# A chunk's VectorE work moved to the ends of six steps, a block's small operations to three steps

## What was changed

A chunk's work on VectorE, which stood partly at the start of a step (`chunk_pairs`) and partly at its end (`chunk_sums`), is one function at the end of the step, in stages 3, 4, 5, 7, 8 and 9 (before: 3, 4, 5, 7 and 8, with two parts in stage 7). The stages of ScalarE and SyncE behind it move on by one step. A block's work, before in stages 5 and 6, is in stages 5, 9 and 24; the two products of the sums move from the first part to the second. The statistics are stored at stage 25 and loaded at stage 4 of the block's first chunk, apart from the chunk's data. A block starts every 30 steps instead of 31, its first chunk 22 steps behind it instead of 12. The ring of difference tiles has 3 places instead of 2. The scales' setting moves to two steps later, behind the step's main work.

```diff
-XR, HR, YR, OR, RR, DR = 7, 4, 3, 2, 3, 2
+XR, HR, YR, OR, RR, DR = 7, 4, 3, 2, 3, 3
-BASE0, BASE_LEAD = 16, 12
+BASE0, BASE_LEAD = 16, 22
-BLOCK_STEPS = 31
+BLOCK_STEPS = 30
@@ load_chunk: sync
-            sp.wait_ge(b_stored, 48 * (j + 1))
+            sp.wait_ge(b_stored, 48 * j + 32)
...
+        def load_stats(j):
+            sp.wait_ge(b_stored, 48 * (j + 1))
+            if j:
+                sp.wait_ge(c_chosen, j * NW)
...
-                if stage_of(BASE_AT, t, 7) is not None:
-                    store_stats(BASE_AT[t - 7])
-                if chunk_at(t, 10) is not None:
-                    store_chunk(chunk_at(t, 10))
+                if stage_of(BASE_AT, t, 25) is not None:
+                    store_stats(BASE_AT[t - 25])
+                if chunk_at(t, 11) is not None:
+                    store_chunk(chunk_at(t, 11))
...
+                if chunk_at(t, 4) is not None and chunk_at(t, 4) % NW == 0:
+                    load_stats(chunk_at(t, 4) // NW)
@@ scalar
-                if chunk_at(t, 8) is not None:
-                    k = chunk_at(t, 8)
+                if chunk_at(t, 9) is not None:
+                    k = chunk_at(t, 9)
                     act.wait_ge(c_err, k + 1)
...
-                if chunk_at(t, 9) is not None:
-                    k = chunk_at(t, 9)
+                if chunk_at(t, 10) is not None:
+                    k = chunk_at(t, 10)
                     act.wait_ge(c_chosen, k + 1)
@@ vector
         def base_sums(j):
...
-            tt(base_link, pb[:, 0:2, :, :], ab[:, :, :, :], ab[:, :, :, :], ALU.mult)
-            tt(base_link, pb[:, 2, :, :], ab[:, 0, :, :], ab[:, 1, :, :], ALU.mult)
             for ch in range(2):
                 sums(base_link, lb[:, ch, :], ab[:, ch])
                 sums(base_link, HI[:, ch, :], ab[:, ch], ALU.max)
                 sums(base_link, LO[:, ch, :], ab[:, ch], ALU.min)
+
+        def base_spreads():
...
+            tt(base_link, pb[:, 0:2, :, :], ab[:, :, :, :], ab[:, :, :, :], ALU.mult)
+            tt(base_link, pb[:, 2, :, :], ab[:, 0, :, :], ab[:, 1, :, :], ALU.mult)
             for i in range(3):
                 sums(base_link, SQ[:, i, :], pb[:, i])
-
-        def base_small(j):
...
             tt(b, HI, HI, LO, ALU.subtract)
...
+
+        def base_inverse():
...
             tt(b, U, CC[:, 0, :], CC[:, 1, :], ALU.mult)
...
-        def chunk_pairs(t):
+        def chunk_work(t):
+            if chunk_at(t, 3) is not None:
...
+            if chunk_at(t, 4) is not None:
...
             if chunk_at(t, 5) is not None:
...
-
-        def chunk_sums(t):
...
-            if chunk_at(t, 7) is not None:
-                k = chunk_at(t, 7)
+            if chunk_at(t, 8) is not None:
+                k = chunk_at(t, 8)
                 ts(link, cp[:, 0, :, :], cp[:, 0, :, :], MAGIC, MAGIC, ALU.add, ALU.subtract)
...
-            if chunk_at(t, 8) is not None:
-                k = chunk_at(t, 8)
+            if chunk_at(t, 9) is not None:
+                k = chunk_at(t, 9)
                 dve.wait_ge(c_err2, k + 1)
...
                 if u >= 0:
                     diff_of(STEPS[u])
-                chunk_pairs(t)
-                if flag is None and t == GUESS + LAG + 3:
...
+                if flag is None and t == GUESS + LAG + 5:
+                    dve.wait_ge(guessed, 1)
...
                 if stage_of(BASE_AT, t, 5) is not None:
                     base_sums(BASE_AT[t - 5])
-                if stage_of(BASE_AT, t, 6) is not None:
-                    base_small(BASE_AT[t - 6])
-                chunk_sums(t)
+                if stage_of(BASE_AT, t, 9) is not None:
+                    base_spreads()
+                if stage_of(BASE_AT, t, 24) is not None:
+                    base_inverse()
+                chunk_work(t)
```

More of the change, by code:

```diff
@@ L494, in load_chunk @@
                 sp.dma_start(ca[:, ch, :, :], of).then_inc(c_in, 16)
[L495 to L499, removed]
+        def load_stats(j):
+            sp.wait_ge(b_stored, 48 * (j + 1))
+            if j:
+                sp.wait_ge(c_chosen, j * NW)
+            of = p.stat_scr[j * 8:j * 8 + 8].rearrange("(a b) g k -> a b (g k)", a=1)
+            sp.dma_start(bs[:, :], of.broadcast_to([C, 8, W // GW * STATS * 4])).then_inc(s_in, 16)
         def store_chunk(k):
@@ L807, in base_sums @@
             dve.wait_ge(b_quant, j + 1)
-            SQ, HI, LO = tb[:, 0:3, :], tb[:, 4:6, :], tb[:, 6:8, :]
+            HI, LO = tb[:, 4:6, :], tb[:, 6:8, :]
             if j:
                 dve.wait_ge(b_stored, 48 * j)
-            tt(base_link, pb[:, 0:2, :, :], ab[:, :, :, :], ab[:, :, :, :], ALU.mult)
-            tt(base_link, pb[:, 2, :, :], ab[:, 0, :, :], ab[:, 1, :, :], ALU.mult)
             for ch in range(2):
@@ L816, in base_sums @@
                 sums(base_link, LO[:, ch, :], ab[:, ch], ALU.min)
+        def base_spreads():
+            SQ, S11, S12 = tb[:, 0:3, :], tb[:, 0:2, :], tb[:, 2, :]
+            HI, LO = tb[:, 4:6, :], tb[:, 6:8, :]
+            SS, C12, U = tb[:, 8:10, :], tb[:, 10, :], tb[:, 11, :]
+            CC, F = tb[:, 16:18, :], tb[:, 18:20, :]
+            tt(base_link, pb[:, 0:2, :, :], ab[:, :, :, :], ab[:, :, :, :], ALU.mult)
+            tt(base_link, pb[:, 2, :, :], ab[:, 0, :, :], ab[:, 1, :, :], ALU.mult)
             for i in range(3):
                 sums(base_link, SQ[:, i, :], pb[:, i])
-        def base_small(j):
[L821 to L824, removed]
             b = base_link
@@ L834, in base_small @@
             stt(b, C12, U, -1.0 / 64, S12, ALU.mult, ALU.add)
+        def base_inverse():
+            C12, U, V, M, T, NM = tb[:, 10, :], tb[:, 11, :], tb[:, 12, :], tb[:, 13, :], tb[:, 14, :], tb[:, 15, :]
+            CC = tb[:, 16:18, :]
+            b = base_link
             tt(b, U, CC[:, 0, :], CC[:, 1, :], ALU.mult)
@@ L871, in of_blocks @@
             return t[:, kind]
-        def chunk_pairs(t):
+        def chunk_work(t):
+            if chunk_at(t, 3) is not None:
+                k = chunk_at(t, 3)
+                dve.wait_ge(c_quant, k + 1)
+                sums(link, G3, cd[:, k % 2])
+            if chunk_at(t, 4) is not None:
+                k = chunk_at(t, 4)
+                for i in range(2):
+                    dve.wait_ge(c_prod, 2 * k + 1 + i)
+                    sums(link, G[:, i, :], cp[:, i])
             if chunk_at(t, 5) is not None:
@@ L1015, in _ @@
                     diff_of(STEPS[u])
-                chunk_pairs(t)
-                if flag is None and t == GUESS + LAG + 3:
-                    dve.wait_ge(guessed, 1)
-                    scales_of(p, nc, sc_link, sc, guess[:, 1:2])
-                    nc.vector.memset(part[:, 3:4], 0.0).then_inc(scaled, 1)
                 if 1 <= t <= N:
@@ L1030, in _ @@
                                             ).then_inc(guess_part, 1)
+                if flag is None and t == GUESS + LAG + 5:
+                    dve.wait_ge(guessed, 1)
+                    scales_of(p, nc, sc_link, sc, guess[:, 1:2])
+                    nc.vector.memset(part[:, 3:4], 0.0).then_inc(scaled, 1)
                 if stage_of(BASE_AT, t, 5) is not None:
                     base_sums(BASE_AT[t - 5])
-                if stage_of(BASE_AT, t, 6) is not None:
-                    base_small(BASE_AT[t - 6])
-                chunk_sums(t)
+                if stage_of(BASE_AT, t, 9) is not None:
[3 more added lines that the diff above has]
+                chunk_work(t)
                 if flag is None and t == 1:
```

## What the kernel has to compute

```python
x = conv2d_same(relu(conv2d_same(x, w1, b1)), w2, b2) + x
x_left = pad(x[..., :W - 1])                      # one column to the right
xc = x - x_left
In_max = abs(xc).max()
x1 = part_quant1(xc, In_max, BIT)                 # round(xc / lsb) * lsb
d1 = 8x8 blocks of x1[0]                          # (block, channel, 64)
a_base = concat([d1[channel 0], d1[channel 1], ones])
flat = (spread of channel 0 < 1e-6) & (spread of channel 1 < 1e-6)
ATA = a_base @ a_base.T;  ATA = where(det(ATA) == 0, eye3, ATA)
r = a_base.T @ (inv(ATA) @ a_base @ d1)           # least squares fit
r1 = part_quant1(r, In_max, BIT)
rr = where(sum((d1 - r1) ** 2) <= 10 and not flat, r1, d1)
return rr + x_left
```

## Baseline

| | |
|---|---|
| median of 3 runs | 5055.97 us (5055.81 to 5058.46) |
| profiled execution: its time, its span | 5053.35 us, 5051.6 us |
| TensorE busy | 4943.2 us (98%) |
| VectorE busy | 4356.3 us (86%) |
| GpSimd busy | 2958.8 us (59%) |
| ScalarE busy | 2630.0 us (52%) |
| DMA, mean | 204 GB/s |

### Its profile

The page is one execution under the profiler, slowest core; times in us unless marked ns, Lnnn a source line. Parts: engine busy times, 40 slices in busy tenths (PEclk is TensorE's granted clock), DMA queues, the critical chain, the costliest instruction groups (busy, mean ns, idle before and its releaser), DMA issues. The chain is left out here.

```text
span 5051.6 us, 61251 instructions
## 1 busy us (share of the span) xinstructions
PE 4943.2 (98%) x21048; PEld 3978.0 (79%) x21048; DVE 4356.3 (86%) x3619; ACT 2630.0 (52%) x2481; POOL 2958.8 (59%) x1102
## 2 busy tenths in 40 slices
PE   8999999999999999899999999999999999999998
PEld 7787777878787877777788888888888888888886
DVE  6778888888889889999888888888888888888876
ACT  4455555555555555455555555555555555555553
POOL 3243444444444446677666666666666666666665
PEclk9999999999999999999999999999999999999999
DMA  4566665666666656666578888888888888888864
GB/s 129 159 179 176 182 174 150 160 152 162 158 161 159 161 150 166 158 178 175 167 232 261 250 260 262 260 257 253 262 259 254 260 259 255 261 254 256 260 175 130
DMA packets 675193, 1032.47 MB, mean 204 GB/s; under 512 B 206907, under 2 KB 272443, under 8 KB 674875
## 3 DMA queue, kind: packets, MB, share of 16 engines
q1 hardware_dynamic: 674034, 1028.41, 72.0%
q10 hardware_dynamic: 840, 0.07, 0.0%
HBM read 546.32 MB, written 403.88 MB: 188 GB/s over the span
## 5 line engine op out<-in xcount | busy, mean ns | idle before, releaser
L584 POOL TENSOR_TENSOR xl_a<-xt_a,xh_a 128x1024 fp32r<-128x1024 f32 x584 | 1463.7, 2506 | 1960.3 <-ACT xh_a L656 1952.7
L752 PE MATMUL P<-xh_a,w1hn 128*128 128x512 f32 x3456 | 1375.4, 398 | 76.1 <-ACT P L664 71.5
L940 DVE TENSOR_TENSOR diff_a<-yt_a 128x1024 f32<-128x1024 f32 x584 | 1374.9, 2354 | 62.7 <-DMA d_scratch<-diff_a 60.2
L752 PE MATMUL P<-hh_a,w2hn 128*128 128x512 f32 x3456 | 1369.3, 396 | 7.0 <-ACT P L673 3.8
L754 PE MATMUL P<-xl_a,w1hn 128*128 128x512 f32 x3456 | 1372.1, 397 | 0.0
L756 PE MATMUL P<-hh_a,w2ln 128*128 128x512 f32 x3456 | 1370.4, 397 | 0.0
L756 PE MATMUL P<-xh_a,w1ln 128*128 128x512 f32 x3456 | 1368.8, 396 | 0.0
L754 PE MATMUL P<-hl_a,w2hn 128*128 128x512 f32 x3456 | 1365.9, 395 | 0.0
L664 ACT ACTIVATE P<-P,bias,keep 128x1024 f32<-128x1024 f32 x576 | 677.6, 1176 | 1261.9 <-PE P L756 916.0
L594 POOL TENSOR_TENSOR ot_a<-yt_a,rt_a 128x1024 f32<-128x1024 f32 x365 | 1199.1, 3285 | 104.1 <-DVE yt_a L932 103.7
L673 ACT ACTIVATE P<-P,bias,keep 128x1024 f32<-128x1024 f32 x576 | 678.0, 1177 | 1074.1 <-PE P L756 1074.1
(11 more groups left out here) (118 smaller groups left out, 1690.4 us busy)
## 6 DMA issues: line engine op xcount, KB each, us to landing
xt_a<-in_x SPq DMA_DIRECT2D x1168, 192.0 KB, 3.3
out<-ot_a SPq DMA_DIRECT2D x730, 192.0 KB, 2.8
fy_a<-y_scratch SPq DMA_DIRECT2D x96, 1024.0 KB, 5.7
out<-fy_a SPq DMA_DIRECT2D x96, 1024.0 KB, 5.4
y_scratch<-yt_a SPq DMA_DIRECT2D x438, 192.0 KB, 2.7
xt_a<-in_x SPq DMA_DIRECT2D x1168, 64.0 KB, 3.1
rt_a<-rr_scratch SPq DMA_DIRECT2D x365, 192.0 KB, 3.4
hh_a<-hh_a SPq DMA_DIRECT2D x576, 66.0 KB, 2.4
```

What stands on the lines that cost most here:

```text
L584: nc.gpsimd.tensor_tensor(out=data(xl, s % 2), in0=xt[:, s % XR, :, :], in1=data(xh, s % 2).bitcast(F32), op=ALU.subtract).then_inc(x_spli ...
L752: nc.tensor.matmul(out, wh[:, k, :], high[:, slot, at:at + W], start=False, stop=False, skip_group_check=True)
L940: nc.vector.tensor_tensor(out=diff[:, d, :, :], in0=yt[:, i, :, 1:W + 1], in1=yt[:, i, :, 0:W], op=ALU.subtract).then_inc(y_diff, 1)
```

## Forecast, written ahead of the run

TensorE, busy for 4943 of 5052 us, was taken to bound the kernel. Early 32 plus late 12 makes 44 us, less 2 us for new waits: 5056 - 42 = 5014 us, range 4998 to 5034 us.

## Timing with the edit

The changed kernel takes 4962.0 us (median of 4 runs, 4960.16 to 4966.16), against 5055.89 us before (4 runs, 5052.62 to 5058.46).

What follows compares the result with a forecast made beforehand.

Steps and rivals of the forecast that it cites:

- the chain of waits: From 250 to 2460 us TensorE waits 65.7 us for ScalarE's seed, which needs VectorE's low part, behind chunk and block work.
- Early bursts: Before about 1930 us, a block's work in two steps stalls TensorE; cutting it up gives back some 32 us.
- Slow running behind the gaps: No term for it: a VectorE change was said to give back only TensorE's idle time.
- After 1900 us: After 1930 us the last block's burst goes, the rest is too much VectorE work; 12 of 34 us won.
- Third difference buffer: The third buffer only removes waits of VectorE that TensorE doesn't feel; no gain in the sum.
- New small waits: New small waits in the changed kernel take 2 us off the gain of 44 us.
- The way to a slower kernel: After 1930 us, end-of-step chunk work collides with GpSimd, costing 1 us on some 58 steps: near 5080 us; slower chance 0.03.

## Looking back

### Why the prediction was wrong

The change gave 94 us where 42 were forecast. The direction was right, and so was the chain of waits. The forecast was 32 us early (up to 1900 us), 12 us late (1900 to 2460 us), less 2 us for new waits. By the two profiled spans it was 35.0 us of idle time early, 31.4 us late, 24 us of slow running that was not in the sum, and some 2 us elsewhere.

The main cause of the gain is that VectorE no longer makes the low part of the ReLU output too late. ScalarE seeds the next accumulator only behind it, and TensorE waited for that seed: 65.7 us before, none after. With the waits went the slow stretches behind them. Two steps of the forecast failed: it took VectorE's late busy time for work, and it priced a stall by its idle time alone.

- **Early bursts, forecast 32 us: right in size, in part by luck.** The forecast said that a block's work in two steps in a row stalls TensorE once a block, and that cutting it up would give back the idle time ahead of 1900 us. Idle time fell there from 35.0 to 0 us. But the block's split, to which the forecast gave nearly all of it, did not do this by itself. With the block's part alone (two difference buffers, chunk work as before) the kernel took 5028.7 us and still lost 15.8 us there. A third difference buffer alone won 9.9 us of idle time there, and the forecast had put it at nothing. VectorE did not fall behind by more than a step either, as the forecast had it: in the burst near 1290 us two low parts began 15.76 us apart, 7.4 us more than the 8.39 us of a step.
- **Slow running behind the gaps, left out: 24 us.** The forecast counted idle time only. This step failed too, and it is the largest single miss. Behind a gap of about 4 us TensorE ran at a granted clock of 0.50, and its matmuls started 0.43 us apart instead of 0.23. Counted in matmuls, the two kernels differ by 90.6 us between 250 and 2460 us, of which 66.4 us are idle time. The rows for it lay before the forecast: from 1284 to 1310 us, the burst of a block, the granted clock was 0.93, and TensorE made 88 matmuls in 21.92 busy us, where 94 fit at 0.2331 us each.
- **After 1900 us, forecast 12 of 34 us, measured 31.4 of 34.0.** This is the step that failed. The forecast took VectorE's 234.6 busy us of 250 as work that has to be done and that the change hardly lessens. It was not all work: it holds waiting for GpSimd. From 1900 to 2400 us the difference operation took 2394 ns on the mean before and 1686 ns after, and 1.22 us where GpSimd was idle when it began. In that stretch VectorE was busy 8.75 us a step before (479.56 us in 1974/36 steps) and 7.98 us after (471.97 us in 2129/36 steps), with a chunk every 7.5 steps instead of 7.75. So it came down below the 8.39 us that TensorE needs for a step's 36 matmuls. With the chunk's part of the change alone, and the statistics loaded apart, TensorE was idle for 0 of the last 300 us, where it had been idle for 15.7. VectorE was in the wrong order, not overloaded.
- **What of the chunk's part works late.** Both the place in the step and the spreading over one more step. With two of the chunk's stages put back between the difference and the low part the kernel took 4983.9 us, and with two stages joined again at the end of the step 4973.9 us, against 4962.0. Late idle time was 36.8 us with neither, 17.1 us with the spreading alone, 12.4 us with the place alone and 2.6 us with both, so the second of the two is worth less than the first. ScalarE's late wait for the low part goes the same way: 160.8, 106.1, 52.0 and 22.1 us. How the place works inside a step was read from one chunk only: the additions stay as slow, and the differences near them wait less for GpSimd.
- **Third difference buffer, forecast nothing, wrong.** It was held to remove only waits of VectorE that TensorE doesn't feel. Alone it made the kernel 14.4 us faster (ratio 0.9972, 0.9961 to 0.9983), all of it ahead of 1900 us. VectorE's wait of 55.3 us for the difference's store falls into the steps of the first pair, up to 5.2 us at a time, and with the third buffer it is gone. The likely path is that it added to VectorE's lateness in a burst: the first burst's idle time went from 7.2 to 4.1 us.
- **New small waits, forecast 2 us, did not come.** TensorE waits 2.4 us for the transfers of a tile's edge rows, and 3.1 us before.
- **The way to a slower kernel**, chunk work at the end of the step holding back the next difference and low part after 1900 us, did not come: the two additions still take 2.7 and 3.3 us on the mean, against 1.22 us for the fast difference of the same size, but a step has the slack for it.

The parts don't add up one by one. Three buffers alone gave 14 us, the block's part alone 25, the chunk's part with the separate load 38, each against the kernel before of its own comparison, in sum 78 of 94 us. And the chunk's part without the separate load of the statistics gave nothing (ratio 0.9992, 0.9982 to 1.0001): SyncE then waited 72.6 us for a finished chunk ahead of that load, and the transfers of the edge rows behind it made TensorE wait 23.5 us. With the load moved that wait was gone. What each part is worth beside the others, beyond the combinations run, stays open, as does how much a 30-step block or the later setting of the scales does by itself.

### What to carry to other kernels

When the engine that bounds a kernel is in short stalls, count its instructions in a stretch against a full one, not its idle time: that shows also what it loses behind the stall. A helper engine that is busy for 96% of a stretch, as VectorE was here, need not be short of time; ask what one operation costs alone, and what the bounding engine waits for within the step. Put what others wait for first, spread the rest over steps, and check that no load in an in-order queue waits for what has been moved later.

### What the runs showed of the hardware

VectorE's tiny operations can wait for a running operation of GpSimd. Two products on 128x4 operands took 4.36 us in a block's burst in the kernel before, from 1287.90 us on, and ended with the second of two GpSimd operations. Those two, and then the same two products in the kernel after, where no GpSimd operation ran:

```profile
1287.70 2.45 POOL L584 TENSOR_TENSOR xl_a<-xt_a,xh_a 128x1024 fp32r<-128x1024 f32 x1 [5.73 <-ACT xh_a L656]
1290.10 2.14 POOL L629 TENSOR_TENSOR cp_a<-cd_a,ca_a 128x1024 f32<-128x1024 f32 x1
1368.45 0.36 DVE L794 TENSOR_TENSOR lb_a<-lb_a,tb_a 128x4 f32<-128x4 f32 x2
```

The low part, which reads one operand from PSUM, did not slow down: it took 1.22 us on the mean in both kernels over the whole span, while the difference, with both operands in SBUF, took 2.35 and 2.26 us. The Trainium skill, page "GPSIMD Engine Reference", section 1 (Specifications), says that the interfaces to SBUF are shared with VectorE and that instructions with two SBUF inputs contend. The trace agrees, with 0.36 against 4.36 us for the same two products.

The low clock did not come behind every wait. From 2350 to 2376 us the kernel before has 2.8 us of idle time in 26 us, and the granted clock stays at 1.00.

```profile
2350.00:2376.00 26.00, 23.22 (x98) 17.85 (x96) 25.76 (x20) 11.63 (x11) 17.52 (x6) 1.00 0.61 153
```
